# The last turn of a two-layer transformer kernel, written anew: feed forward on two bank pairs, maxima ahead of exponentials, output in two parts

## The diff under test

Only the last turn gets another order and other buffers. The products of the projections are taken in another order (key scores and their columns first, then queries, values last), and in other banks. The feed forward alternates between two pairs of banks for gate and up, as the other turns do, and its steps stand between those of the ranking chain; two of four hidden blocks are quantized ahead of the maxima and two after. All 14 maxima stand ahead of the first exponential. The multiplication of the first two probability tiles by `times` goes from GpSimd to VectorE. The sum of attention and feed forward is formed in one bank: the output projection adds onto the feed forward's result. Turning the heads, projecting, adding and storing are done in two parts, of three token blocks and of one, and SyncE issues the two stores.

```diff
+LAST_SCORE_TILES1 = [("score1", n) for n in range(len(MAX_TILES1))] + [("exp1", n) for n in range(len(EXP_TILES1))]
 SCORE_TILES1 = ([("score1", n) for n in range(10)] + [("exp1", 0), ("exp1", 1), ("score1", 10), ("exp1", 2), ("score1", 11),
                 ("exp1", 3), ("score1", 12), ("score1", 13)] + [("exp1", n) for n in range(4, len(EXP_TILES1))])
...
-LAST_FFN = (("quantize1", None, 4), ("xqT1", None, 6), ("ffn_in1", 0, 8), ("ffn_mul1", 0, 11),
-            ("ffn_in1", 1, 11), ("ffn_mul1", 1, 14), ("ffn_in1", 2, 15), ("ffn_mul1", 2, 17),
-            ("quantize_h1", 0, 18), ("ffn_in1", 3, 20), ("ffn_mul1", 3, 21), ("ffn_turn1", 0, 22),
-            ("quantize_h1", 1, 22), ("ffn_out1", 0, 22), ("ffn_turn1", 1, 44), ("ffn_out1", 1, 44),
-            ("ffn_turn1", 2, 46), ("quantize_h1", 2, 47), ("ffn_out1", 2, 47), ("quantize_h1", 3, 65),
-            ("ffn_turn1", 3, 69), ("ffn_out1", 3, 69), ("result1", None, 69))
...
 def last_schedule():
 
     order = []
+    tiles1 = iter(range(len(MAX_TILES1)))
 
     def add(*names):
         order.extend((name, None) if isinstance(name, str) else name for name in names)
-
-    add("statistics1", "normalize1", "xT1", "in1", "values_in1", "turn_scores1", ("ahead1", 0), ("ahead1", 1),
-        ("ahead1", 2), ("ahead1", 3), "ranks1", "picks1", "gather1", "split_q1", "keys_in1", "split_k1",
-        "gathered_in1", "gathered1", "ranks_qk1", "masks_qk1", "ranks_kq1", "masks_kq1")
-    tiles1 = iter(range(len(MAX_TILES1)))
 
     def maxima1(count):
         for _, n in zip(range(count), tiles1):
             add(("score1", n), ("max1", n))
 
-    maxima1(6)
-    add(("negate1", 0), ("turn_maxima1", 0))
+    add("statistics1", "normalize1", "xT1", "scores_in1", "turn_scores1", "quantize1", "xqT1", "queries_in1",
+        ("ffn_in1", 0), ("ahead1", 0), ("ahead1", 1), ("ahead1", 2), ("ahead1", 3), "ranks1", ("ffn_gate1", 1),
+        "picks1", "gather1", ("ffn_up1", 1), "split_q1", ("ffn_mul1", 0), ("quantize_h1", 0),
+        "keys_in1", ("ffn_in1", 2), "split_k1", "gathered_in1", "values_in1", "gathered1", "values_own1",
+        ("ffn_mul1", 1), ("ffn_mul1", 2), "ranks_qk1", ("ffn_in1", 3), "masks_qk1", "ranks_kq1",
+        ("quantize_h1", 1), "masks_kq1", ("ffn_turn1", 0), ("ffn_mul1", 3), ("ffn_out1", 0), ("ffn_turn1", 1))
+    maxima1(2)
+    add(("ffn_out1", 1), "preload1")
     maxima1(4)
-    for n, (t, g) in enumerate(EXP_TILES1):
-        maxima1(MAX1_BY_EXP[n])
-        if n == 4:
-            add(("negate1", 1))
-        add(("exp1", n))
-        if n in VALUES_AT:
-            add(("values1", VALUES_AT.index(n)))
-        if t and g == 8:
-            add(("copy_out1", t - 1))
-        if t and g is None:
-            add(("turn_out1", t - 1), ("divide1", t - 1))
-        if n == 4:
-            add(("turn_maxima1", 1), ("values1", 1))
-    add(("values1", NB - 1), ("copy_out1", NB - 1), ("turn_out1", NB - 1), ("divide1", NB - 1), "turn_heads1", "out1", "att1")
-
-    merged = []
-    for n, step in enumerate(order):
-        merged += [(name, k) for name, k, behind in LAST_FFN if behind == n] + [step]
-    return merged
+    add(("score1", 6), ("negate1", 0), ("turn_maxima1", 0), ("max1", 6))
+    next(tiles1)
+    maxima1(7)
+    add(("negate1", 1), ("exp1", 0), ("exp1", 1), ("turn_maxima1", 1), ("times1", 0), ("times1", 1),
+        ("exp1", 2), ("exp1", 3), ("exp1", 4), ("values1", 0), ("copy_out1", 0), ("quantize_h1", 2), ("exp1", 5),
+        ("values1", 1), ("copy_out1", 1), ("exp1", 6), ("turn_out1", 0), ("quantize_h1", 3), ("divide1", 0),
+        ("exp1", 7), ("exp1", 8), ("values1", 2), ("copy_out1", 2), ("ffn_turn1", 2), ("turn_out1", 1), ("divide1", 1),
+        ("exp1", 9), ("exp1", 10), ("ffn_out1", 2), ("ffn_turn1", 3), ("turn_out1", 2), ("divide1", 2),
+        ("heads1", 0), ("values1", 3), ("copy_out1", 3), ("ffn_out1", 3), ("turn_out1", 3), ("project1", 0),
+        ("divide1", 3), ("result1", 0), ("heads1", 1), ("project1", 1), ("result1", 1))
+    return order
...
         def ffn_banks(last_turn, t):
 
-            return (score_banks[2], score_banks[3]) if t % 2 and not last_turn else (g_ps, u_ps)
-
-        def ffn_gated(last_turn, t):
-            return hT[:, 0:FF] if t % 2 and not last_turn else sgf
+            return (score_banks[2], score_banks[3]) if t % 2 else (g_ps, u_ps)
+
+        def ffn_gated(t):
+            return hT[:, 0:FF] if t % 2 else sgf
+
+        def ffn_turn_bank(last_turn, t):
+
+            return o_ps[:, :] if last_turn and t < 2 else u_ps
+
+        def score_tiles1(last_turn):
+            return LAST_SCORE_TILES1 if last_turn else SCORE_TILES1
+
+        def scol_bank(last_turn):
+
+            return score_banks[2] if last_turn else score_banks[1]
+
+        def values_bank(last_turn):
+            return y_ps[:, :] if last_turn else score_banks[0]
+
+        PARTS = (range(0, NB - 1), range(NB - 1, NB))
+
+        def part_tokens(part):
+            return slice(P * PARTS[part][0], P * PARTS[part][-1] + P)
...
+                if i is None:
+                    for part, blocks in enumerate(PARTS):
+                        sp.wait_ge(result_ready, at(result_ready, j, part + 1))
+                        blocks = slice(blocks[0], blocks[-1] + 1)
+                        sp.dma_start(out[bass.ds(j, 1)].rearrange("a (n p) c -> p (a n) c", p=P)[:, blocks, :],
+                                     x1b[:, blocks, :]).then_inc(stored, 16)
...
-            def negated_maxima(b, l, part):
-
-                if part:
+            def negated_maxima(b, l, part, last_turn=False):
+
+                if last_turn:
+                    pe.wait_ge(hqT_ready, at(hqT_ready, b, 2))
+                elif part:
...
-            def values_in1(b):
+
+            def queries_in1():
+                nc.tensor.matmul(s0[:, 512:1024], wqk[1][:, 0, :], xext[:, :, 0:P], start=True, stop=True).then_inc(q_psum[1], 1)
+
+            def values_in1(b, last_turn):
                 pe.wait_ge(srow_ready, at(srow_ready, b, 1))
+                bank = values_bank(last_turn)
                 for t in range(NB):
-                    last = nc.tensor.matmul(s0[:, blk(t)], xext[:, t, 0:P], wv1[:, :], start=True, stop=True)
+                    last = nc.tensor.matmul(bank[:, blk(t)], xext[:, t, 0:P], wv1[:, :], start=True, stop=True)
                 last.then_inc(v_psum[1], 1)
 
-            def key_score_columns(b):
+            def key_score_columns(b, last_turn):
                 pe.wait_ge(srow_ready, at(srow_ready, b, 1))
-                pe.wait_ge(q_rounded[1], at(q_rounded[1], b, 1))
-                transposes([s0[:, 512 + P * t:640 + P * t] for t in range(NB)], [srow[:, blk(t)] for t in range(NB)],
+                if not last_turn:
+                    pe.wait_ge(q_rounded[1], at(q_rounded[1], b, 1))
+                transposes([scol_bank(last_turn)[:, blk(t)] for t in range(NB)], [srow[:, blk(t)] for t in range(NB)],
                            cf("ident32"), scol_psum)
 
-            def ranks(b):
+            def ranks(b, last_turn):
 
                 pe.wait_ge(ahead_ready, at(ahead_ready, b, NB))
-                pe.wait_ge(v_ready[1], at(v_ready[1], b, 1))
+                if not last_turn:
+                    pe.wait_ge(v_ready[1], at(v_ready[1], b, 1))
...
-                    pe.wait_ge(neg_copied[1], at(neg_copied[1], b, 1))
+                    pe.wait_ge(neg_copied[1], at(neg_copied[1], b, 2 if last_turn else 1))
                 else:
                     pe.wait_ge(o_copied[1], at(o_copied[1], b, t))
-                    if t == 1:
+                    if t == 1 and not last_turn:
...
-            def ffn_in(b, i, t):
+            def ffn_gate(b, i, t):
                 last_turn = i is None
-                gate, up = ffn_banks(last_turn, t)
+                gate, _ = ffn_banks(last_turn, t)
                 if t == 0:
                     pe.wait_ge(xqT_ready, at(xqT_ready, b, 1))
                     if not last_turn:
                         pe.wait_ge(onT_ready[1], at(onT_ready[1], b, 1))
-                elif last_turn:
-                    pe.wait_ge(hf_ready, at(hf_ready, b, t))
-                elif t == 1:
+                elif t == 1 and not last_turn:
                     pe.wait_ge(max_done[0], at(max_done[0], i, MAXIMA0))
-                else:
+                elif t >= 2:
                     pe.wait_ge(hf_ready, at(hf_ready, b, t - 1))
                 nc.tensor.matmul(gate[:, 0:FF], xqT[:, blk(t)], wgate1[:, :], start=True, stop=True)
+
+            def ffn_up(i, t):
+                _, up = ffn_banks(i is None, t)
                 nc.tensor.matmul(up[:, 0:FF], xqT[:, blk(t)], wup1[:, :], start=True, stop=True).then_inc(ff_psum, 1)
...
             def ffn_turn(b, last_turn, t):
                 pe.wait_ge(hq_ready, at(hq_ready, b, t + 1))
                 if t:
                     pe.wait_ge(hqT_ready, at(hqT_ready, b, t))
-                else:
+                elif not last_turn:
```

(105 more changed lines are left out.)

66 lines of the change are left out of this document (38 added, 28 removed).

## What the kernel has to compute

```python
# layer 1 attention (16 heads of 8 features, K_SPARSE = 64)
q, k, v = x @ Wq.T + bq, x @ Wk.T + bk, x @ Wv.T + bv      # by heads
key_scores = x @ Wks + bks
masked = where(causal, key_scores, -inf)
top_k_idx = minimum(top_k(masked, 64), pos)                # same index more than once early on
probs = softmax(einsum('bhtd,bhtkd->bhtk', q, k[top_k_idx]) / sqrt(8))
att = einsum('bhtk,bhtkd->bhtd', probs, v[top_k_idx]) @ Wo.T + bo
# layer 1 feed forward (128 -> 352 -> 128)
def fp4_linear(x, w): return fp4_quant_dequant(x) @ fp4_quant_dequant(w).T
ffn = fp4_linear(silu(fp4_linear(x, w_gate)) * fp4_linear(x, w_up), w_down)
x = x + att + ffn                                          # x on the right: layer norm of layer 0's result
...
```

## Baseline

| what | before |
|---|---|
| median of three executions | 641.05 us (640.05 to 647.59) |
| the profiled execution's own time | 638.38 us |
| its span | 636.6 us |
| TensorE busy over the span | 528.9 us (83%) |
| VectorE | 455.4 us (72%) |
| ScalarE | 271.9 us (43%) |
| GpSimd | 119.5 us (19%) |
| granted TensorE clock, mean | 0.927 |

### One profiled run, no edit

One profiled execution on the slowest core, in us unless ns is written; L12 is line 12 of the kernel. 1 busy time (PEld: TensorE's weight loads), 2 busy tenths in 40 slices (PEclk: granted clock), 3 DMA queues, 4 the chain that ended last, 5 costly groups with the idle time before them and its releaser, 6 DMA issues.

```text
span 636.6 us, 11644 instructions
## 1 busy us (share of the span) xinstructions
PE 528.9 (83%) x4469; PEld 355.7 (56%) x4469; DVE 455.4 (72%) x1148; ACT 271.9 (43%) x508; POOL 119.5 (19%) x214
## 2 busy tenths in 40 slices
PE   4896797998799798998789798997888894768676
PEld 3785334686467346776457346775566353545454
DVE  3798596778875795778875796778885665677651
ACT  4421484441234594441234595441243781320342
POOL 2610162100200162100200162100200461000300
PEclk9998698999899798999999799999899996776799
DMA  6420111023000112024000112023000000050000
GB/s 192 142 50 18 53 51 49 2 76 120 3 3 3 53 50 68 1 75 120 2 4 2 54 50 67 2 89 90 3 3 3 4 3 16 25 153 2 1 3 18
DMA packets 20503, 27.31 MB, mean 43 GB/s; under 512 B 3297, under 2 KB 19169, under 8 KB 19297
## 3 DMA queue, kind: packets, MB, share of 16 engines
q1 hardware_dynamic: 18336, 25.54, 13.1%
q10 hardware_dynamic: 2112, 1.05, 0.5%
HBM read 18.25 MB, written 7.93 MB: 41 GB/s over the span
## 4 chain that ended last, share of the span: by engine, by line
PE 49%; DVE 28%; issue 10%; ACT 7%; DMA 2%; POOL 2%; SPq 1%; ACTq 0%; DVEq 0%; POOLq 0%
DVE negm L1498 5%; PE o_ps L911 4%; PE gu_ps L818 4%; DVE negm L1421 4%; PE scores L894 4%; PE y_ps L837 3%; PE scores L1044 3%; PE scores L1027 2%; PE scores L870 2%; PE scores L1032 2%; PE gu_ps L739 2%; PE o_ps L739 2%; PE o_ps L1073 2%; ACT probs L1744 2%; DVE hb L1411 2%
## 5 line engine op out<-in xcount | busy, mean ns | idle before, releaser
L1890 POOL TENSOR_SCALAR_AFFINE_SELECT probs<-probs 128x128 f32<-128x128 f32 (+2 forms) x176 | 70.9, 411 | 133.6 <-ACT probs L1707 128.3
L1707 ACT ACTIVATE probs<-scores 128x512 f32<-128x512 f32 (+1 forms) x176 | 84.5, 576 | 17.7 <-PE scores L894 17.5
L1421 DVE TENSOR_REDUCE negm<-scores 128x1 f32<-128x512 f32 (+3 forms) x113 | 67.7, 640 | 20.8 <-PE scores L872 19.9
L1744 ACT ACTIVATE probs<-scores 128x1024 f32<-128x1024 f32 x44 | 44.5, 1024 | 77.8 <-PE scores L1048 69.2
L1498 DVE TENSOR_REDUCE negm<-scores 128x4 f32<-128x768 f32 (+1 forms) x56 | 54.2, 991 | 15.8 <-PE scores L1032 15.0
L1917 POOL TENSOR_TENSOR probs<-probs,const 128x1024 f32<-128x1024 f32 x8 | 18.9, 2383 | 217.8 <-ACT probs L1744 217.8
L818 PE MATMUL gu_ps<-wgu,xnT 128*128 128x256 f32 x224 | 58.7, 387 | 1.2 <-issue 1.2
L894 PE MATMUL scores<-qs,ks 99*128 99x512 bf16 (+3 forms) x256 | 50.9, 332 | 10.5 <-DVE kparts L1346 7.9
L1692 ACT ACTIVATE sg<-gu_ps 128x256 f32<-128x256 f32 x56 | 21.5, 384 | 63.8 <-PE gu_ps L818 60.9
L911 PE MATMUL o_ps<-probs,vaug 128*16 128x128 f32 (+3 forms) x512 | 47.0, 463 | 1.8 <-POOL probs L1890 1.1
L1027 PE MATMUL scores<-mask_qk,constb 128*128 128x384 bf16 (+1 forms) x112 | 42.8, 382 | 3.7 <-DVE negm L1498 3.3
(11 more groups left out here) (234 smaller groups left out, 1085.9 us busy)
## 6 DMA issues: line engine op xcount, KB each, us to landing
dq<-qparts SPq DMA_DIRECT2D x8, 384.0 KB, 2.5
dk<-kparts SPq DMA_DIRECT2D x4, 528.0 KB, 2.9
ks<-dk SPq DMA_DIRECT2D x4, 528.0 KB
dk<-kparts SPq DMA_DIRECT2D x4, 384.0 KB, 2.5
qs<-dq SPq DMA_DIRECT2D x8, 192.0 KB
qs<-dq SPq DMA_DIRECT2D x12, 128.0 KB
ks<-dk SPq DMA_DIRECT2D x8, 192.0 KB
qs<-dq SPq DMA_DIRECT2D x4, 384.0 KB
```

The costliest lines, as they stand in the source:

```text
L1421: nc.vector.tensor_reduce(negm[0][:, qb, heads[0]:heads[0] + k], src, AX.X, ALU.max, negate=True).then_inc(max_done[0], 1)
L1707: nc.scalar.activation(half_probs(n)[:, 0:w], score_banks[n % 4][:, 0:w], ACT.Exp, scale=SCALE).then_inc(exp_done[0], 1)
L1744: nc.scalar.activation(probs[n % RING][:, :], scores[SCORE_TILES1.index(("exp1", n)) % 2][:, :], ACT.Exp, scale=SCALE).then_inc(exp_done[1 ...
L1890: nc.gpsimd.affine_select(diagonal, diagonal, [[0, len(heads)], [1, P]], ALU.is_ge, 0.0, base=0, channel_multiplier=-1).then_inc(later_zer ...
```

## Measured

The edit saved 3.1% of the run time.

| what | before | after |
|---|---|---|
| median of the executions timed together | 642.66 us (640.05 to 647.59) | 621.29 us (619.13 to 622.48) |
| ratio after to before, 95% interval | | 0.9692 (0.9644 to 0.9739) |
| span of the profiled execution | 636.6 us | 617.4 us |
| last turn in it (last `rstd` on GpSimd to the end) | 102.3 us | 78.7 us |
| TensorE busy in the last turn, 579 recorded products | 70.7 us | 60.8 us |

One of the four executions before, of 647.59 us, belongs to a slower kind that some executions of a kernel show, so the ratio is taken of the other three, whose median is 641.05 us. The kernel became 3.1% faster, by 19.8 us (interval 16.7 to 22.8 us).

What follows compares the result with a forecast made beforehand. No engine is full in the last turn; a chain of short steps waiting for one another bounds it. Savings of 6 us ahead of the maxima, 14 in the middle and 2 in the tail sum to 22: 641.05 to 619 us, range 609 to 629.

Steps and rivals of the forecast that it cites:

- ahead of the maxima: Last turn before the first maximum: shorter path to key ranks 3.4 us, quantization into a gap, about 6 us less together.
- from the first maximum to the last exponential: Middle of the last turn: 35 us forecast against 49.4 us, 14 us less.
- the tail: Last turn's end, 11.2 us: about 2 us less, with only one token block handled behind the last exponential.
- the second trip of the maxima through memory: Middle of the last turn: the first exponentials were to cover this trip; no separate size given.
- The rest: Ahead of the maxima: query product of 1.71 us, value product and part of a feed-forward product leave the path, 3.4 us.
- The rival that the keys' own trip through memory would take this gain back: Ahead of the maxima: the trip takes back 6 us; part of the case of about 645 us, no separate chance.
- Maxima and exponentials: Middle: fourteen maxima at roughly 1.3 us, 18 us; eleven exponentials at 1.02 us with copies and ring waits, about 17 us.
- The rival that the clock would fall through the denser maxima: Middle: TensorE's clock, 0.84, falls; with ring waits the middle takes 55 us, time about 645 us; no separate chance.
- The collision with GpSimd: Middle: third quantization no longer meets GpSimd's multiplication (L1309 1036 ns, twice undisturbed); VectorE takes that over, an estimated 2.5 us.

## Afterwards

### Why the prediction was right

The forecast was 619 us, 22 us less than before, by three terms of the last turn: 6 us ahead of the maxima, 14 us from the first maximum to the last exponential, 2 us in the tail. The time fell by 19.8 us, from 641.05 us to 621.29 us (ratio 0.9692), and by the traces the last turn fell by 23.6 us: 7.0, 15.9 and 0.7 us. That the total came so close is in part luck: the terms were off by +1.0, +1.9 and -1.3 us, and a later start of the last turn, of which no term spoke, took 4.4 us back in the trace.

**The main cause** is that the steps between the first and the last exponential no longer wait for VectorE's and GpSimd's other work and for the second trip of the maxima through memory: this stretch fell from 33.7 to 18.5 us, 15.2 of the 23.6 us. It has two parts that runs priced. First, the third quantization (8.2 us, 589.86 to 598.1 us) and GpSimd's multiplication (4.9 us) stood side by side ahead of the eleventh maximum and of the first products with the values. In the kernel before, two of the quantization's products took 2.57 and 2.54 us beside the multiplication, and TensorE stood 5.61 us until the second had ended:

```profile
592.79 4.92 POOL L1917 TENSOR_TENSOR probs<-probs,const 128x1024 f32<-128x1024 f32 x2 [56.26 <-ACT probs L1744]
592.94 2.57 DVE L1309 TENSOR_TENSOR hb<-hb 128x352 f32<-128x352 f32 x1
595.54 2.54 DVE L1310 TENSOR_TENSOR wgu<-hb,qscale 128x352 f32<-128x352 f32 x1
598.14 0.90 PE L1117 MATMUL gu_ps<-const,wgu 128*128 128x128 f32 x3 [5.61 <-DVE wgu L1310]
```

From the first exponential to the end of the fourteenth maximum the old kernel took 16.7 us. With the quantization alone moved behind the maxima it took 13.1 us, as TensorE then stood 2.80 us for the multiplication; with the multiplication moved to VectorE as well, 9.2 us. The quantizations moved behind it cost 2.3 us there (19.3 instead of 17.0 us), so that the pair is worth 5.2 us from the first maximum on; the time with both moves was 0.9939 of the kernel before (0.9889 to 0.9989). With the quantization alone the last turn was 104.1 us and so no shorter than 102.3 us, but that came with the clock: behind the fourteenth maximum it was 0.72 in that trace, and the stretch took 24.4 us, where with both moves it took 19.3 us at 1.00.

Second, the order: with the old order of score tiles put back alone the changed kernel took 84.3 instead of 78.7 us, of which 5.2 us lie behind the first maximum. The second trip (2.8 us of transfer, with the copy and the issues 4.5 us from 595.95 to 600.47 us) is then no longer covered by exponentials, and TensorE stood 1.92 us for it; in the changed kernel no instruction waits for it. In the times the old order gave 0.9759 and the change 0.9692 of the kernel before, with intervals that overlap a little.

**Ahead of the maxima**, one quantization of 4.2 us was to go into the gap before the keys arrive, for 2.8 us net. With it put back the first maximum came 2.9 us later, or 1.6 us against the slowest of four traces with the changed kernel's order up to there: the forecast lies within that. The rest was forecast as 3.4 us, for products moved behind the path, and came out as 4.1 us. About 0.9 us of it had not been foreseen: the normalization (line 1337 before, 1394 after) took 2.05 us beside a GpSimd addition that began with it, and 1.11 us now that the addition waits for the key scores. The other 3.2 us are read from the traces; no run put the products back, and a part may be the clock, which was 0.66 there before and 0.80 after.

The rival that the keys' own trip through memory would take this gain back was right about the bound and wrong about its size. In three of four traces with the changed kernel's order up to there, TensorE's first scores wait for that trip, for 1.05, 1.15 and 1.83 us; in the profiled execution of the change VectorE's work ends last, by little. The third of these waits, in the trace with the multiplication back on GpSimd:

```profile
572.33 0.61 PE L1049 MATMUL scores<-mask_qk,constb 128*128 128x512 bf16 x1 [1.83 <-DMA ks<-dk]
```

But in all four the first scores start 33.7 to 34.1 us after the last `rstd`, where they started 39.0 us after it before. What VectorE could still save ahead of the maxima would gain little while the keys' trip ends there.

**Maxima and exponentials**: the fourteen maxima were forecast at 1.3 us each, 18 us, from the pace of TensorE before. They took 14.9 us with their negations, at 0.95 us each: VectorE sets that pace, as TensorE's granted clock is 1.00 there instead of 0.72 to 0.80. The exponentials were forecast at 17 us and took 18.5 us. The errors partly cancel: 33.5 us stand against 35 us forecast. The rival that the clock would fall through the denser maxima was wrong in sign: before, TensorE stood 2.07 us for the negation and 5.61 us for the quantization, with a clock of 0.76 over the maxima; afterwards it stands for no longer than 1.1 us there and keeps 1.00. The Trainium skill, "TensorE: Matmul & The Clock Gate", section "What's actually happening", has the clock follow how busy the array has been recently; the trace agrees in direction. What the higher clock is worth can be read where the instructions are the same: the old kernel's first ten maxima, up to the first exponential, took 15.7 us in three traces at a clock of 0.71 to 0.72 and 13.8 us in one at 1.00. That such traces differ at all, with the same work ahead, is not explained. How much of the gain in time the clock gives by itself is not settled: waits of the old kernel filled with idle products gave 98.3 us for the last turn in one trace but a ratio of 0.9988 (0.9950 to 1.0025) in the times.

**The collision with GpSimd** was named as a part of the middle, by the doubled time of one quantization product. With the multiplication put back on GpSimd two VectorE instructions of 0.18 us took 2.27 and 1.95 us. The changed kernel was then 1.9 us longer behind the first exponential, but not through these: TensorE stood 1.14 us until GpSimd's second product had ended, and its clock fell behind that wait. The multiplication itself was forecast at 2.5 us on VectorE and took 2.4 us. The Trainium skill, "SBUF — State Buffer", section "SBUF: two separate sides", calls the port pair of VectorE and GpSimd an exclusive lock that is held for a whole instruction; the trace agrees, since each of the two ends within 0.1 us of the end of one of GpSimd's products of 2.3 us, while a reciprocal between them keeps its 0.29 us.

**The tail** is the term that was mis-sized: 2 us forecast, 0.7 us found. What lies behind the last products with the values did get shorter by 2.4 us: from their start to the end of the span it takes 7.7 us (from 609.72 us) instead of 10.1 us (from 626.48 us). But TensorE takes them up 1.8 us after the last exponential is done (607.93 us), behind feed-forward products and turnings that its order puts first; before, the wait was 0.06 us. The first line is before, the second after:

```profile
626.48 1.07 PE L1073 MATMUL o_ps<-probs,vaug 128*16 128x128 f32 x32 [0.26 <-ACT probs L1744]
609.72 1.07 PE L1095 MATMUL o_ps<-probs,vaug 128*16 128x128 f32 x32
```

With the values put ahead of the turning of the heads alone that wait was 0.5 us, and the tail was 10.04 instead of 10.49 us: most of what the start gained was lost again to ScalarE, which copied the turned heads ahead of the outputs.

**What stays open**: the last turn began 4.4 us later in the trace of the changed kernel (538.70 us) than before (534.27 us), though the order of the earlier turns was not changed. In ten traces it begins at 534.3 to 537.9 us in five kernels with the old front and at 536.5 to 539.9 us in five with the new one. Whether that is chance or belongs to the program was not tried; in the two profiled executions it makes up the whole difference between the 23.6 us of the last turn and the 19.2 us of the span, and the times gave 19.8 us. Of the 23.6 us, runs priced 12.0 to 13.3 us (5.2 for the pair, 5.2 for the order, 1.6 to 2.9 for the gap), each by one trace against another, in which the clock differed too; the rest, the feed forward's second pair of banks, the moved products and the output in two parts among it, is read from the traces alone.

### What to carry to other kernels

Where two engines stand side by side ahead of the same step, taking one away gives only a part until the other goes too (here 16.7, 13.1 and 9.2 us): look at what else ended near the wait before you price a move, and count what the moved work costs where it goes. Compare single traces stretch by stretch, with the granted clock beside each, as the clock alone moved the same maxima from 13.8 to 15.7 us. A round trip through memory was hidden here by finishing all its producers first and letting independent work of the consumers, five exponentials, run meanwhile. When one engine's waits go, size its neighbours' steps by the clock that they will then have, and read the order of the queue behind the last step before you count a shorter tail.

### What the runs showed of the hardware that was not expected

A GpSimd product of two 128x1024 operands (2.3 us each) held up some of VectorE's smallest instructions, scalar operations on 128x22 values, from 0.18 to 2.27 us, while a reciprocal (0.29 us) beside it and a reduction of scores (0.96 us) beside the same products in the kernel with the late quantization kept their times. And the same 32 products with the values took 1.07 us in the changed kernel, 1.62 us behind a wait of 2.80 us with the late quantization, and 1.61 us behind a wait of 1.14 us with the multiplication back on GpSimd: a wait ahead of TensorE can be paid for twice.
